# Attention slots of a gated cross-attention kernel: loads spread over the slots, scores 3 to 4 slots ahead, output product in one run

## The edit

The output-weight pieces are split one slot later than before, and are loaded four slots ahead of the split instead of one, in front of the other loads of the slot. The loads of kt, qt, bias and v are no longer issued together in the first slot of an iteration: v is issued in its third slot, and kt, qt and bias for the iteration after the next in its fifth, seventh and eighth. Scores are computed 3 to 4 slots ahead (before: 1 to 2), bias and mask are added 4 slots ahead, exponentials are taken 2 slots ahead (before: 1). On TensorE a slot becomes: transposes of the next slot, value product of this slot, scores in every other slot, and the 12 output matmuls of the slot before in one run; before, the output matmuls were those of two slots before, and the value product stood in their middle.

```diff
@@ -68,7 +68,7 @@
     out = []
     for it in range(1, ITERS):
         for i in range(2):
-            out.append(("wo", 2 * it + i, PIECE, PPH * (it - 1) + 2 + 2 * i, "dve", "pool"))
+            out.append(("wo", 2 * it + i, PIECE, PPH * (it - 1) + 3 + 2 * i, "dve", "pool"))
     out.append(("w1", 0, PIECE, SLOTS - 7, "act", "pool"))
     out.append(("c1", 0, CH * P, SLOTS - 6, "act", "pool"))
     out.append(("c2", 0, PIECE, SLOTS - 5, "act", "dve"))
@@ -590,14 +590,24 @@
                     it4, p4 = divmod(s - 4, PPH)
                     if it4 % G == G - 1 and it4 < ITERS:
                         store_x1(PPH * (it4 // G) + p4)
-                if p == 0 and it + 1 < ITERS:
-                    load_kt(it + 1)
-                    load_qt(it + 1)
-                    load_bias(it + 1)
+                for n in range(NP):
+                    lead = 4 if PIECES[n][0] == "wo" else 1
+                    if n < 2 and s == 0 or n >= 2 and PIECES[n][3] - lead == s:
+                        load_piece(n)
+                if s == 0:
+                    load_kt(1)
+                    load_qt(1)
+                if s == 1:
+                    load_bias(1)
+                if p == 2 and it + 1 < ITERS:
                     load_v(it + 1)
-                for n in range(NP):
-                    if n < 2 and s == 0 or n >= 2 and PIECES[n][3] - 1 == s:
-                        load_piece(n)
+                if it + 2 < ITERS:
+                    if p == 4:
+                        load_kt(it + 2)
+                    if p == 6:
+                        load_qt(it + 2)
+                    if p == 7:
+                        load_bias(it + 2)
                 if it % G == G - 1 and it < ITERS:
                     load_x(PPH * (it // G) + p)
                 if s == SLOTS - 6:
@@ -721,11 +731,11 @@
             pool.wait_ge(pool_wlo, 2 * len(JOBS))
             for i in range(2):
                 pool.memset(pt[i][:, :, :, :, :], 0.0).then_inc(pool_zero, 1)
-            do_bm(0)
-            do_bm(1)
+            for s in range(4):
+                do_bm(s)
             for s in range(SLOTS + 5):
-                if s + 2 < SLOTS:
-                    do_bm(s + 2)
+                if s + 4 < SLOTS:
+                    do_bm(s + 4)
                 if s == SLOTS - 4:
                     do_rstd(LN)
                     do_rstd(LN + 1)
@@ -891,16 +901,18 @@
                                bank[f_bank[("ht", t, k)]][:, 0:w * P], ACT.Copy).then_inc(act_h, 1)
 
             exps(0)
+            exps(1)
+            probs_t(0)
             for s in range(SLOTS + 5):
+                if s + 1 < SLOTS:
+                    probs_t(s + 1)
+                if s + 2 < SLOTS:
+                    exps(s + 2)
                 if s < SLOTS:
-                    probs_t(s)
-                if s + 1 < SLOTS:
-                    exps(s + 1)
+                    chi(s)
                 if s == SLOTS - 1:
                     fx_hi(0)
                     fx_hi(1)
-                if 0 <= s - 1 < SLOTS:
-                    chi(s - 1)
                 if s == SLOTS + 1:
                     for k in range(4):
                         sel(0, k)
@@ -1237,22 +1249,24 @@
                     .then_inc(dve_o, 1)
 
             dve.wait_ge(act_gate, 1)
-            scores(0)
-            probs(0)
+            for s in range(2):
+                scores(s)
+                probs(s)
+            scores(2)
             for s in range(SLOTS + 5):
-                if s + 1 < SLOTS:
-                    scores(s + 1)
-                if 0 <= s - 3 < SLOTS:
-                    add_wo(s - 3)
-                if s + 1 < SLOTS:
-                    probs(s + 1)
+                if 0 <= s - 2 < SLOTS:
+                    add_wo(s - 2)
+                if s + 2 < SLOTS:
+                    probs(s + 2)
+                if s < SLOTS:
+                    clo(s)
+                if s + 3 < SLOTS:
+                    scores(s + 3)
                 if s == SLOTS - 1:
                     fx_lo(0)
                     fx_lo(1)
                 if s == SLOTS:
                     low_rank(0)
-                if 0 <= s - 1 < SLOTS:
-                    clo(s - 1)
                 for n in range(NP):
                     if PIECES[n][3] == s:
                         split(n)
@@ -1537,17 +1551,17 @@
                 mm.then_inc(pe_ou, 1)
 
             scores(0)
-            for s in range(SLOTS + 2):
-                if s % 2 == 0 and s + 2 < SLOTS:
-                    scores(s // 2 + 1)
+            scores(1)
+            probs_t(0)
+            for s in range(SLOTS + 1):
+                if s + 1 < SLOTS:
+                    probs_t(s + 1)
                 if s < SLOTS:
-                    probs_t(s)
-                if 0 <= s - 2:
-                    project_out(s - 2, range(2))
-                if 0 <= s - 1 < SLOTS:
-                    attend(s - 1)
-                if 0 <= s - 2:
-                    project_out(s - 2, range(2, HG))
+                    attend(s)
+                if s % 2 and s + 3 < SLOTS:
+                    scores((s + 3) // 2)
+                if s:
+                    project_out(s - 1, range(HG))
                 if s == SLOTS - 2:
                     f_transpose_x(0)
                     f_transpose_x(1)
```

## The program it belongs to

```python
B, S, D, H, DH = 32, 64, 512, 32, 128
q, k, v = layernorm(x) @ Wq, ctx @ Wk, ctx @ Wv          # (B, S, H*DH) each
score = einsum('bqhd,bkhd->bhqk', q, k) / sqrt(DH) + position_bias
score = where(mask, score, -inf)
probs = where(mask, softmax(score), 0)
ctx_o = einsum('bhqk,bkhd->bqhd', probs, v)              # 32 heads of 128
x = x + tanh(g_xattn) * (ctx_o.reshape(B, S, H*DH) @ Wo)
# then a feed-forward with one neuron picked in each block of 32:
inter = layernorm(x) @ c1.T @ c2.T
idx = argmax of inter in each of the 56 blocks
x = x + tanh(g_ffn) * (relu(w1[idx] . layernorm(x)) @ w2t[idx])
```

## Baseline

| what | before |
| --- | --- |
| median of 3 runs | 2078.28 us |
| the profiled execution: time, span | 2080.62 us, 2078.6 us |
| TensorE matmul busy, share of the span | 1962.4 us, 94% |
| VectorE busy | 1092.9 us, 53% |
| ScalarE busy | 769.6 us, 37% |
| GpSimd busy | 975.7 us, 47% |
| stretch 1400 to 1500 us (attention): TensorE, VectorE, ScalarE busy | 90.07, 56.02, 51.87 us |
| same stretch: granted clock, DMA share, GB/s | 0.97, 0.69, 215 |
| stretch 1300 to 1400 us: TensorE busy, granted clock, DMA share, GB/s | 80.34 us, 0.90, 0.70, 211 |
| loads of kt and qt: KB each, count of each | 2048.0, 16 |
| loads of v, KB each, count | 512.0, 64 |

### Its profile

How to read it: one execution, slowest core, us unless ns; L and a number is a source line. 1 busy time by engine, 2 the same in 40 slices (tenths; PEclk the granted TensorE clock), 3 DMA queues, 4 the chain that set the end, 5 groups by cost and what they waited for, 6 DMA issues and landing times. The chain is left out here.

```text
span 2078.6 us, 32380 instructions
## 1 busy us (share of the span) xinstructions
PE 1962.4 (94%) x12220; PEld 1685.2 (81%) x12220; DVE 1092.9 (53%) x1748; ACT 769.6 (37%) x1963; POOL 975.7 (47%) x772
## 2 busy tenths in 40 slices
PE   7999999999999999999799999779999978999999
PEld 6999888899988888887677777667777756888887
DVE  5333574333454643343455555555555687777673
ACT  3223343322333333333455555445555533212221
POOL 7766688766687877773122222122221343211210
PEclk9999999999999999999899999989999989999999
DMA  4555665554555544776766667766657242000000
GB/s 150 183 169 168 202 210 177 187 167 148 177 178 195 180 171 158 275 224 209 191 197 226 182 186 200 216 208 225 183 169 205 81 153 61 21 26 26 21 16 21
DMA packets 185578, 329.54 MB, mean 159 GB/s; under 512 B 11856, under 2 KB 118480, under 8 KB 176464
## 3 DMA queue, kind: packets, MB, share of 16 engines
q1 hardware_dynamic: 185424, 327.47, 49.4%
HBM read 214.17 MB, written 113.25 MB: 158 GB/s over the span
## 5 line engine op out<-in xcount | busy, mean ns | idle before, releaser
L1331 PE MATMUL bank<-tokens_hi,wkq_hi 128*128 128x512 f32 x896 | 351.6, 392 | 11.4 <-DVE tokens_lo L967 9.7
L1332 PE MATMUL bank<-tokens_lo,wkq_hi 128*128 128x512 f32 x896 | 350.1, 391 | 0.0
L1333 PE MATMUL bank<-tokens_hi,wkq_lo 128*128 128x512 f32 x896 | 350.0, 391 | 0.0
L654 POOL TENSOR_TENSOR wkq_lo<-raw_wkq,wkq_hi 128x768 fp32r<-128x768 f32 (+1 forms) x128 | 287.7, 2267 | 122.4 <-ACT wkq_hi L763 122.1
L1331 PE MATMUL bank<-wv_s_hi,tokens_hi 128*128 128x256 f32 x896 | 254.3, 284 | 1.5 <-POOL wv_s_lo L654 1.5
L1333 PE MATMUL bank<-wv_s_hi,tokens_lo 128*128 128x256 f32 x896 | 253.6, 283 | 0.0
L1332 PE MATMUL bank<-wv_s_lo,tokens_hi 128*128 128x256 f32 x896 | 253.5, 283 | 0.0
L1331 PE MATMUL bank<-wo_hi,attn_t_hi 128*128 128x512 f32 x512 | 229.4, 448 | 2.8 <-DVE attn_t_lo L1128 2.8
L686 POOL TENSOR_TENSOR wo_lo<-raw,wo_hi 128x1024 fp32r<-128x1024 f32 x30 | 71.1, 2369 | 317.0 <-DVE wo_hi L1087 317.0
L834 ACT ACTIVATE exp<-scores,negmax 128x64 f32<-128x64 f32 x512 | 171.9, 336 | 112.0 <-DVE negmax L1109 108.5
L1331 PEld LDWEIGHTS bank<-tokens_hi,wkq_hi 128*128 128x128 f32 x896 | 169.1, 189 | 49.2 <-DVE tokens_lo L967 10.7
(11 more groups left out here) (115 smaller groups left out, 3955.3 us busy)
## 6 DMA issues: line engine op xcount, KB each, us to landing
k_t<-c SPq DMA_DIRECT2D x128, 256.0 KB, 2.4
v_by_head<-c SPq DMA_DIRECT2D x128, 256.0 KB, 2.2
q_t<-c SPq DMA_DIRECT2D x128, 256.0 KB, 2.2
kt<-k_t SPq DMA_DIRECT2D x16, 2048.0 KB, 8.1
qt<-q_t SPq DMA_DIRECT2D x16, 2048.0 KB, 12.7
v<-v_by_head SPq DMA_DIRECT2D x64, 512.0 KB, 9.0
raw_wkq<-in_wk SPq DMA_DIRECT2D x32, 512.0 KB, 3.9
raw_wv<-in_wv SPq DMA_DIRECT2D x16, 1024.0 KB, 5.8
```

Of the source, the lines that this page charges most:

```text
L654: pool.tensor_tensor(lo, job_raw(r)[:, a:b, :], hi.bitcast(F32), ALU.subtract)\
L1331: pe.matmul(o, a[0], b[0], start=first_mm, stop=False, skip_group_check=not grouped)
L1332: pe.matmul(o, a[0], b[1], start=False, stop=False, skip_group_check=not grouped)
L1333: return pe.matmul(o, a[1], b[0], start=False, stop=last_mm, skip_group_check=not grouped)
```

## Forecast, written ahead of the run

TensorE was taken to bound attention, with gaps: 81 us of waits and lost clock plus 13 us for switches, less about 5 us for remaining waits, gave a forecast of 1989 us, range 1960 to 2030.

## Timing with the edit

Run time went down by 4.6%.

The changed kernel takes 1981.93 us (median of four runs, 1981.14 to 1984.87), beside 2079.74 us for the kernel before in the same comparison. The ratio is 0.9535, with a 95% interval from 0.9517 to 0.9552.

The account below looks back on a forecast made before the run.

Parts of the forecast that it names:

- The step that put the TensorE waits down to the output-weight pieces: Attention: TensorE's 16 waits for probabilities, 70.2 us in all, follow VectorE's waits for output weights; loading these earlier removes the cause.
- Its picture of them, queued in the DMA behind the next iteration's loads: Attention: the output-weight piece VectorE awaited for 18.56 us stood in the DMA queue behind the next iteration's loads.
- The lost clock: Attention: behind the 17.13 us gap an output matmul lasts 0.63 instead of 0.39 us; waits and lost clock total 81 us.
- The sum: Attention: 81 us of waits and lost clock, plus 13 us for fewer switches, less about 5 us for remaining waits.
- The stretch from 1100 to 1600 us: Attention: 365 matmuls of line 1331 in 500 us make 91 slots at 5.48 us, so 128 slots take 701 us.
- the undisturbed slot: Attention on TensorE: 4.07 us without scores plus at most 0.77 us for half the scores, 4.84 us, 620 us for 128.
- The switch term: TensorE in attention: moving the value product out of the output matmuls saves switches, estimated 0.1 us a slot or 13 us.
- The strongest way to end slower: Attention: a deeper ScalarE-VectorE chain or load held in SyncE's queue sets 5.6 us a slot, about 2094 us; slower 0.05.

## Afterwards

### Why the prediction was right

The attention stage consists of 128 slots, 8 to an iteration, and each iteration needs two pieces of output weights (512 KB each), which VectorE splits. The main cause of the 97.8 us is that in the kernel before the first piece of each iteration was issued too late. It stood behind v in SyncE's program, v stood behind the release of the old v, and VectorE, which runs in program order, waited 83.2 us in all for pieces to land. TensorE then waited 75.3 us for probabilities (11.3 us of this stay after the change), and behind most of these waits its clock was lower. With nothing changed but that the pieces are issued four slots ahead and in front of the other loads, the kernel took 1986.16 us beside 2074.74 us: 88.6 us, most of the gain.

The step that put the TensorE waits down to the output-weight pieces was right. Its picture of them, queued in the DMA behind the next iteration's loads, was only half of it. VectorE's longest wait lasted 18.56 us, from 1335.9 to 1354.5 us, and the first 11.3 us of it passed before the piece was issued at all, at 1347.24 us. In this iteration the other loads did hold the piece back, but through the issue: kt, qt and bias went out from 1323.98 us on, SyncE then needed 18.80 us to issue v, and the DMA engines were 0.99 busy from 1320 to 1350 us. The first iteration was alike, with 17.29 us to issue v. In the others it was the wait for the old v and then v's own issue of 4.3 to 5.0 us. With the 7 MB burst left in place the waits vanished once the pieces stood ahead of it. So what decided was the place in the issuing engine's program.

The lost clock was right as well. In the 4 us behind TensorE's wait of 17.13 us the profile before shows a granted clock of 0.50, the level of 1.2 GHz:

```profile
1359.00:1363.00 4.00, 4.00 (x13) 3.21 (x12) 2.11 (x6) 2.19 (x10) 0.03 (x1) 0.50 1.01 430
```

The short waits did not all cost clock. In the 7 us behind each of TensorE's 16 waits for probabilities from 990 to 1690 us the mean granted clock was 0.54 to 0.76 behind 13 of them and 1.00 behind three (waits of 1.8 to 3.1 us); one of either kind, behind waits of 2.61 and 3.07 us:

```profile
1131.80:1138.80 7.00, 6.99 (x23) 5.64 (x24) 3.58 (x8) 2.79 (x11) 0.47 (x1) 0.56 0.98 414
...
1402.12:1409.12 7.00, 6.74 (x39) 5.63 (x39) 5.20 (x11) 4.56 (x20) 2.23 (x2) 1.00 1.00 426
```

After the change the granted clock is 1.00 from 990 to 1570 us. The Trainium skill ("TensorE: Matmul & The Clock Gate", section "What's actually happening") says that a gate passes only a part of TensorE's clock pulses, depending on how busy the engine has been, so that it works at 1.2 or 2.4 GHz; the trace agrees, with 0.50 behind a wait of 17.13 us, and output matmuls of 0.63 us there and 0.39 us a few us later.

The sum: the prediction counted 81 us for waits and lost clock, from a slot of 5.48 us that would shrink to 4.84 us, plus 13 us for fewer switches, less 5 us for waits that stay: 89 us. Attention alone shrank by 100.8 us (722.8 to 622.0 us): 64.0 us of waits (75.3 to 11.3 us), about 7 us from the shorter pair of slots (64 x 0.11 us), and a remainder of 30 us. The clock accounts for it: what the granted clock fell short of 1.00 in the 7 us behind the 16 waits adds up to 27.7 us, an estimate from those rows. The rest of the program gave 5 us back. So the waits and the clock brought about 94 us where the prediction had 76 net, the switches 7 where it had 13, and the rest of the program cost 5 where it had nothing. That the forecast came within 7 us is in part luck: these errors offset each other. The shortfall in waits and clock has two sources. The stretch from 1100 to 1600 us, which gave 701 us for 128 slots, leaves out the 12.5 us wait of the first iteration, and attention really took 722.8 us; and the undisturbed slot was sized a little high, since half of a pair is 4.77 us before and 4.71 us after, not 4.84 us.

The switch term was named rightly and its size is a matter of what it is compared with. Against the kernel before, the pair shortens by only 0.11 us, 7 us in all. The new order saves two of four entries into output matmuls, about 0.18 us, but the old order had its scores in a cheaper place: behind output matmuls they started 0.32 us after the last one instead of 0.23 us, while behind the value product they start 0.99 us after it, where an output matmul starts after 0.81 us. With the value product and the scores put back into the middle of the output matmuls of the changed kernel the pair grows by 0.16 us and the time by 15.7 us.

The strongest way to end slower, a deeper chain between ScalarE and VectorE or a load held back in SyncE's queue, did not come: TensorE was busy for all of 990 to 1570 us, and the DMA had the room that was counted on, with 222 GB/s at a busy share of 0.74.

What the prediction did not see is how much of the change is redundant. With the loads of kt, qt, bias and v dealt out alone the kernel took 1987.06 us, with the engines' order alone 2006.68 us, and with the split one slot later alone 2014.55 us, all beside 2074.74 us. Each of them gives the piece more time between its issue and its use, so their gains (88, 68 and 60 us) don't add up: all together they gave 97.8 us.

### What to carry to other kernels

When a compute engine waits for a small load, look in the issuing engine's queue at what stands ahead of it, and above all at which of those loads waits for a buffer to come free; moving the small load in front of that wait was worth 88.6 us here, with no byte less moved. When several parts of a change each give the same load more time, try one alone before reckoning their gains together. Read a gap of TensorE as more than its length: 64 us of waits removed came with about 28 us of lower clock behind them.

### What the runs showed of the hardware that was not expected

Issuing a transfer takes SyncE much longer when much has been issued just before. In the kernel before, the four transfers of v (2 MB together) took 4.3 to 5.0 us to issue in 13 iterations, and 17.29 and 18.80 us in the two where 5 MB of kt, qt and bias had been issued within the 3 us before them; in that time nothing behind them could be issued. With the pieces alone moved in front, one such issue took 23.18 us. From 1325 to 1344 us, during the issue of 18.80 us, the 16 DMA engines were fully busy at 348 GB/s, so a backlog in the queue fits; no run varied it by itself. The kernel after has one such place, at its start:

```profile
974.86 0.61 SPq L496 DMA_DIRECT2D bias_in<-in_bias  x1
975.51 18.51 SPq L503 DMA_DIRECT2D v<-v_by_head  x4
```

The Trainium skill ("Perfetto Trace Analysis", section "DMA Instruction — HWDGE (DVE, Sync)") says that the profiled window of such an instruction runs from a wait for a lock, over the use of the block that makes the descriptors, to a signal at the end, and leaves out the movement of data. The 4.3 to 5.0 us do not contradict this, while the 18.51 us show that the same window can become four times as long behind 5 MB of other loads.
